# Attentions' last unit in the loop's order, second norm's roots first, second attention's first scores and exponential moved up

### What does this kernel compute?

```python
x = x + tanh(g_xattn[0]) * wkv(..., layernorm(x), ctx)
x = x + tanh(g_ffn[0]) * qlinear(silu(gate) * up)          # hidden width 704, norm 1 ahead of it
x = x + tanh(g_xattn[1]) * causal_attention(layernorm(x), ctx, ctx)   # 16 heads of 16: "attention 0"
x = x + tanh(g_ffn[1]) * mixture_of_experts(layernorm(x))   # 32 experts and a shared one
x = x + tanh(g_xattn[2]) * attention_int8(layernorm(x), ctx, ...)     # 16 heads of 16: "attention 1"
x = x + tanh(g_ffn[2]) * bit_linear(rms_norm(silu(bit_linear(x, w_gate)) * bit_linear(x, w_up)), w_down)
x = x + tanh(g_xattn[3]) * cached_attention(layernorm(x), ...)
x = x + tanh(g_ffn[3]) * quantized_gated_network(layernorm(x))
```

### Which lines change?

It touches six places. Norm 1 is no longer normalised in its first half between the updates of sequences 6 and 7, but whole after the last moments. ScalarE loads the table with silu by name behind norm 1's copies. The last unit of both attentions goes through banks 4 and 5, in the loop's order. In attention 1 the first scores are issued ahead of the second half's transposes, and on ScalarE and VectorE the second half's query rows are copied behind the first exponential and the second subtraction. GpSimd's last two rows of weights wait until VectorE has rounded four rows. Two `keep_busy` calls are changed: four matmuls instead of two, and a wait for one maximum fewer.

```diff
--- before.py
+++ after.py
@@ -764,7 +764,7 @@
                     rms(0)
                     pool.wait_ge(f2_scaled, 1)
                     rms(1)
-                    pool.wait_ge(f2_scaled, 2)
+                    pool.wait_ge(f2_rounded[1], PAIRS)
                 pool.wait_ge(f2_sq, b + 2)
                 nc.gpsimd.tensor_tensor(H2[:, b, :], H2[:, b, :], LNW[:], ALU.mult).then_inc(f2_weighted, 1)
 
@@ -884,6 +884,7 @@
             split_hi(1, FIRST_HALF)
             pair_folded(1)
             split_hi(1, SECOND_HALF)
+            nc.scalar.preload_act_table_set("silu_and_others")
             act.wait_ge(fold_stored, 2 * 16)
             def weights_back(first, end, bank):
 
@@ -932,25 +933,20 @@
                     nc.scalar.activation(AVT[:, u % 2], ps[:, 6, 0:2 * P], ACT.Copy).then_inc(at_avT, 1)
 
                 for s in range(2 * B + 2):
-                    if s == 2 * B:
-                        act.wait_ge(at_pT, 16 * a + s)
-                        act.wait_ge(at_av, 16 * a + s - 2)
-                        nc.scalar.activation(PT[:, (s - 1) % 2].rearrange("p h q -> p (h q)"),
-                                             ps[:, 0:2, :].rearrange("p b n -> p (b n)"), ACT.Copy).then_inc(at_evac, 1)
                     if s >= 2:
                         back_out(s - 2)
                     between(s)
-                    if 1 <= s < 2 * B:
+                    if 1 <= s <= 2 * B:
                         act.wait_ge(at_pT, 16 * a + s)
                         if s >= 3:
                             act.wait_ge(at_av, 16 * a + s - 2)
                         nc.scalar.activation(PT[:, (s - 1) % 2].rearrange("p h q -> p (h q)"),
                                              ps[:, 4:6, :].rearrange("p b n -> p (b n)"), ACT.Copy).then_inc(at_evac, 1)
-                    if s == 0 and a == 1:
-                        query_rows(1)
                     if s < 2 * B:
                         act.wait_ge(at_shift, 16 * a + s + 1)
                         nc.scalar.activation(EX[:, s % 2], EX[:, s % 2], ACT.Exp, scale=scale(s // 2)).then_inc(at_exp, 1)
+                    if s == 0 and a == 1:
+                        query_rows(1)
 
             def sum_w2(s):
 
@@ -1299,11 +1295,9 @@
             for b in range(B):
                 dve.wait_ge(y_psum, b + 1)
                 update(0, b, ps[:, 2 + b % 2, 0:C], TG[:, 0:1])
-                if b == B - 2:
-                    layer_norm(1, halves=(0,))
             last_moments(1)
 
-            layer_norm(1, halves=(1,))
+            layer_norm(1)
             split_lo(1)
 
             def weight_scales(cols):
@@ -1386,7 +1380,7 @@
                             dve.wait_ge(at_pT, 16 * a + s - 1)
                         nc.vector.tensor_tensor(EX[:, s % 2], sc, MX[:, s % 2].rearrange("p (h a) -> p h a", a=1).broadcast_to([P, HK, P]),
                                                 ALU.subtract).then_inc(at_shift, 1)
-                    if a == 1 and s == 0:
+                    if a == 1 and s == 1:
                         query_rows(1)
                     if s >= 2:
                         finish(s - 2)
@@ -1959,13 +1953,10 @@
                         last.then_inc(at_scores, 1)
                     if s == 0 and a == 0:
                         transpose_ln(2, SECOND_HALF, 6)
+                    if s == 0 and a == 1:
+                        transpose_ln(4, SECOND_HALF, 4, rounded, 0)
                     if s == 1 and a == 1:
                         queries_l2(1)
-                    if s == 2 * B:
-
-                        pe.wait_ge(at_exp, 16 * a + s)
-                        pe.wait_ge(at_shift, 16 * a + s - 1)
-                        transpose_probs(s - 1, 0)
                     if s >= 2:
 
                         if a == 0 and s < 4:
@@ -2100,7 +2091,6 @@
             keep_busy(7, rounded, 1)
             transpose_ln(4, FIRST_HALF, 0, rounded, 0)
             queries_l2(0)
-            transpose_ln(4, SECOND_HALF, 4, rounded, 0)
             pe.wait_ge(kv2_ready, KC * 2 + PAIRS)
             attention(1, LT, V2, False)
 
@@ -2150,8 +2140,8 @@
                             last = nc.tensor.matmul(ps[:, 2 * j + m, :], QT[:, k, b * P:(b + 1) * P],
                                                     WT2[:, m, k * HID2 + j * NB:k * HID2 + (j + 1) * NB], start=k == 0, stop=k == KC - 1)
                     last.then_inc(f2_psum, 1)
-            keep_busy(2, f2_h, 2 * B)
-            keep_busy(2, f2_amax, B)
+            keep_busy(2, f2_h, 2 * B, 4)
+            keep_busy(2, f2_amax, B - 1)
             keep_busy(2, f2_scaled, 1)
             for b in range(B + 1):
                 if b < B:
```

### Where does the old version spend its time?

How to read it: one execution, slowest core, us unless ns; L and a number is a source line. 1 busy time by engine, 2 the same in 40 slices (tenths; PEclk the granted TensorE clock), 3 DMA queues, 4 the chain that set the end, 5 groups by cost and what they waited for, 6 DMA issues and landing times.

```text
span 692.7 us, 10094 instructions
## 1 busy us (share of the span) xinstructions
PE 616.7 (89%) x3376; PEld 440.4 (64%) x3396; DVE 500.4 (72%) x880; ACT 341.9 (49%) x551; POOL 299.0 (43%) x263
## 2 busy tenths in 40 slices
PE   4997998998899999999999999997888776699776
PEld 3555765555477888888888888884455432477553
DVE  6997767898595666656575757557889698863796
ACT  3863353898433334333333334322676548534584
POOL 4001323333424666566566666653233256610154
PEclk9999999999799999999999999999999899899999
DMA  8820003500305333434333243101100000000001
GB/s 293 287 83 30 1 1 102 231 1 1 107 1 204 108 129 114 143 128 137 128 106 129 106 135 119 63 1 56 36 1 2 1 1 0 1 1 1 0 16 46
DMA packets 26936, 52.89 MB, mean 76 GB/s; under 512 B 3106, under 2 KB 15732, under 8 KB 26516
## 3 DMA queue, kind: packets, MB, share of 16 engines
q1 hardware_dynamic: 26900, 52.43, 22.0%
HBM read 49.66 MB, written 2.76 MB: 76 GB/s over the span
## 4 chain that ended last, share of the span: by engine, by line
PE 59%; DVE 17%; ACT 9%; issue 3%; POOL 1%; ACTq 0%; DVEq 0%; POOLq 0%
PE ps L2038 25%; PE ps L2047 13%; PE ps L1935 3%; ACT EX L953 3%; DVE EX L1387 2%; PE ps L1894 2%; DVE MX L1384 2%; PE ps L1881 2%; ACT PT L947 1%; PE ps L1956 1%; PE ps L2169 1%; DVE T L1722 1%; PE ps L1788 1%; PE ps L2150 1%; PE ps L1776 1%
## 5 line engine op out<-in xcount | busy, mean ns | idle before, releaser
L732 POOL TENSOR_TENSOR HE<-HE,CE 128x512 f32<-128x512 f32 x64 | 103.6, 1619 | 103.0 <-DVE HE L1500 96.9
L977 ACT ACTIVATE SGE<-ps 128x512 f32<-128x512 f32 x68 | 40.7, 598 | 158.9 <-PE ps L2038 158.9
L1500 DVE TENSOR_TENSOR HE<-SGE,ps 128x512 f32<-128x512 f32 x68 | 46.4, 682 | 83.8 <-ACT SGE L977 83.8
L2038 PE MATMUL ps<-LH,WH 128*128 128x512 f32 x272 | 84.0, 390 | 0.0
L2038 PE MATMUL ps<-LH,WL 128*128 128x512 f32 x272 | 83.8, 389 | 0.0
L2038 PE MATMUL ps<-LL,WH 128*128 128x512 f32 x272 | 83.7, 389 | 0.0
L1506 DVE TENSOR_TENSOR HLE<-HE,HHE 128x512 fp32r<-128x512 f32 x64 | 51.3, 802 | 15.2 <-ACT HHE L984 15.2
L2038 PEld LDWEIGHTS ps<-LH,WH 128*128 128x128 f32 x272 | 51.2, 188 | 10.8
L2038 PEld LDWEIGHTS ps<-LL,WH 128*128 128x128 f32 x272 | 51.1, 188 | 10.6
L2038 PEld LDWEIGHTS ps<-LH,WL 128*128 128x128 f32 x272 | 51.1, 188 | 10.6
L735 POOL TENSOR_TENSOR WL<-RAWE,WH 128x768 fp32r<-128x768 f32 x30 | 56.9, 1897 | 0.0
(11 more groups left out here) (331 smaller groups left out, 1286.0 us busy)
## 6 DMA issues: line engine op xcount, KB each, us to landing
CE<-comb SPq DMA_DIRECT2D x32, 512.0 KB, 3.9
RAWE<-in_moe SPq DMA_DIRECT2D x34, 384.0 KB, 4.3
W2F<-in_w SPq DMA_DIRECT2D x1, 3072.0 KB, 13.8
W2S<-in_w SPq DMA_DIRECT2D x8, 384.0 KB, 4.3
RAWGU<-in_wgu SPq DMA_DIRECT2D x1, 1408.0 KB, 6.3
X<-in_x SPq DMA_DIRECT2D x2, 512.0 KB, 4.0
CTXT<-in_ctxT SPq DMA_DIRECT2D x1, 1024.0 KB, 5.1
CTX<-in_ctx SPq DMA_DIRECT2D x1, 1024.0 KB, 8.5
```

The lines of the kernel that those rows point to most:

```text
L732: nc.gpsimd.tensor_tensor(HE[:, g], HE[:, g], CE[:, slot, g * NB:(g + 1) * NB], ALU.mult).then_inc(ce_done, 1)
L1500: nc.vector.tensor_tensor(HE[:, q], SGE[:, q], ps[:, 2 * q + 1, :], ALU.mult).then_inc(up_done, 1)
L2038: last = nc.tensor.matmul(ps[:, 2 * q + m, :], w[:, slot, (2 * m + k) * P:(2 * m + k + 1) * P], x[:, k, g * NB:(g + 1) * NB], start=n == 0 ...
```

### How long did it take before?

| what | value |
|---|---|
| time, median of 3 | 695.58 us |
| the profiled execution's own time | 694.67 us |
| its span | 692.7 us |
| PE busy | 616.7 us (89%) |
| DVE busy | 500.4 us (72%) |
| ACT busy | 341.9 us (49%) |
| POOL busy | 299.0 us (43%) |
| chain that ended last, by engine | PE 59%, DVE 17%, ACT 9%, issue 3% |
| mean granted clock of TensorE | 0.976 |
| granted clock, 168 to 177 us (end of attention 0) | 0.69 |
| granted clock, 543 to 553 us (end of attention 1) | 0.69 |
| granted clock, 592 to 602 us (bit-linear network, rounding) | 0.66 |

### What was expected?

No single engine was taken to bound it: at five seams TensorE waits for a chain of ScalarE, VectorE and GpSimd. 1.1 + 1.2 + 2.0 + 1.1 + 0.8 = 6.2 us off 695.6 gives 689.4; forecast 689.6, range 687.2 to 692.6.

### Faster or slower?

The kernel now needs 1.2% less time.

The changed kernel took 687.9 us (median of 4 runs, 685.6 to 688.82) against 695.2 us for the kernel before (4 runs); the ratio of the runs is 0.9884, 95% interval 0.9867 to 0.9902. By the ratio that is 8.1 us saved of 695.2 (6.8 to 9.2), a time of 687.1 us, a tenth of a microsecond under the range given; the median of the runs themselves lies inside it. The saving was forecast as 6.0 us.

What follows compares the result with a forecast made beforehand.

Steps and rivals of the forecast that it cites:

- the attentions' ends: Both attentions' last unit: in loop order unit 14's product fills TensorE's idle, last return 1.0 us earlier each, 2.0 us together.
- attention 1's start: Second attention's start: with scores and exponential first, the exponential leaves the chain of the second half's queries; 1.1 us.
- Norm 1 and the silu table: Before the first gated network: no early half norm, roots 2.1 us earlier, 1.1 us; table load into idle time, 1.2 us.
- The bit-linear network: Third gated network: first transposes start 2.1 us earlier, but row 7 and the first update bind; 0.8 us remains.
- The way to slower: Held GpSimd delays row 7 and updates over 2 us, attentions' last unit waits for unit 14: 697.2 us; slower 0.02.

### Why the direction was right and the size was short

**The whole.** The forecast was 6.0 us less; 8.1 us less was measured (ratio 0.9884, interval 0.9867 to 0.9902), 687.1 us by the ratio against a range that began at 687.2. The main cause is the attentions' ends: with the last unit put into the loop's order alone, the kernel took 691.36 us against 695.75, ratio 0.9928 (0.9904 to 0.9953), 5.0 of the 8.1 us. The rest is norm 1, the silu table and attention 1's start: with those parts alone it took 689.96 us against 695.27, ratio 0.9941 (0.9915 to 0.9966), 4.1 us. How much of these 4.1 us is the parts' own is less sure, as TensorE's clock was also higher at places that they don't touch (below).

**Norm 1 and the silu table: the sum right, the terms off both ways.** It was said that stopping VectorE for half a norm delays the second half's roots, worth 1.1 us, and that the table's load stands in TensorE's way, worth 1.2 us. Measured in the trace: 2.36 us together, but as 1.60 and 0.79, so that the sum came out is in part luck. The table's place gave less because a wait for a store of the folded weights, 0.49 us, came out from behind it.

**The attentions' ends: the path right, the size wrong.** This is the step that failed: the term of 2.0 us, where the new order alone measured 5.0 us (3.3 to 6.7). An attention works through 16 units, 0 to 15. It was said that unit 14's product with the values would fill TensorE's idle time, and that the last return would come 1.0 us earlier in each attention. From the last exponential to the last reciprocal the traces show 6.61 to 4.93 us and 6.77 to 5.02 us, 1.68 and 1.75 us. The order was followed through rightly, but with the durations in the trace of the kernel before, where the granted clock of these 9 us was 0.69 and 0.66, between TensorE's two levels of 1.2 and 2.4 GHz, behind idle times of 1.97 and 1.93 us. In the changed kernel it was 1.00. Unit 15's product then takes 0.63 us, not 1.06, and its return 0.44, not 0.69: 0.68 us more for each attention, which is nearly all that the traces have over the 1.0 us.

What made the clock higher stays open. With filler matmuls in the gap and the old order the durations were the short ones and attention 1's end took 5.66 us, but the time stayed at 695.18 against 695.75 us (0.9979 to 1.0005). And in the kernel in which only norm 1, the table and attention 1's start were changed, with the old order, no filler and gaps of 1.97 and 1.93 us, they were just as short: its ends took 6.27 and 5.66 us. So the slow clock does not belong to the old order as such; of two traces with it and no filler, one was slow at both ends and one at neither, while all five traces with the new order had ends of 4.92 to 5.02 us. Against the faster of the two old ends the new order saves 1.34 and 0.64 us, together the 2.0 us forecast; against the slower 3.4 us. The 5.0 us of the times are more than either, though their interval reaches down to 3.3; where the rest comes from is not shown. Another 1.05 us of the trace, between attention 0's end and norm 3's first copy, are no fixed gain: with the new order this stretch was 4.37 us in the changed kernel and 5.01 to 5.40 us in four others, with the old one 4.36, 4.70 and 5.42 us.

The Trainium skill, in "TensorE: Matmul & The Clock Gate", under "What's actually happening", says that the array's clock has just two rates and that the same kernel is caught at the slow one for a different number of matmuls from run to run. The traces agree: with an unchanged bit-linear network, the stretch from its last maximum to the next norm was 18.33 to 19.20 us in five kernels, its first sixteen transposes taking 2.74 to 3.62 us.

**Attention 1's start: right within its spread.** It was said that the first exponential would leave the chain of the second half's queries, worth 1.1 us. The changed kernel's trace shows 0.71 us, where TensorE reached the first transposes of the norm ahead of this attention 4.86 us after the normalising began instead of 4.01; with norm 1, the table and this start alone, and the transposes at 3.93 us, it is 1.54 us.

**The bit-linear network: the sign not borne out.** It was said that the first transposes would start 2.1 us earlier, that row 7 and the first update would bind, and that 0.8 us would remain. The first two came true: 2.97 us after the last maximum became 0.88, and TensorE then waited 2.64 us for the first update. That update had come 11.84 us after the last maximum and now came after 12.28, so of the head start nothing reached it. What was also missed is the work behind the wait: row 6's transposes took 1.91 us instead of 1.04, and the stretch grew from 18.41 to 19.94 us. With ten filler matmuls in that wait and nothing else changed it was 18.22 us and the transposes took 1.04, so the trace with the higher clock was 1.72 us shorter, though one trace of each kernel does not show that the filler raised it; without the hold of GpSimd it was 18.03 us, the wait 1.93 us, and the granted clock stayed at 0.97 or more. That is how the profiled executions went. The times don't resolve it: 0.9884 for the change, 0.9897 (0.9863 to 0.9931) with this network put back as before. Even the shortest of these traces, 18.03 us, keeps only 0.4 us of the 2.1 us head start against the 18.41 us of before, and in it TensorE waits for VectorE's rounding.

**The way to slower.** It was said that a GpSimd held until four rows are rounded might delay row 7 and the updates by over 2 us, and that the attentions' last unit might wait for unit 14. Neither came about: the first update was 12.28 us behind the last maximum with the hold and 11.82 us without, and unit 15's transposes start 1.20 us after the start of its exponential, as against 1.19 before.

### What carries over to other kernels?

When a gap on TensorE is closed, the durations read in and behind that gap may not be those of the new kernel, nor even those of the next execution of the old one: look at the granted clock of the stretch, and work the sum with each matmul's duration at 1.0 as well (here 0.63 for 1.06 us). The last unit of a software pipeline is best checked for which independent product of the unit before could run beside its exponential; here the special path that put the last unit first cost 5.0 us. And a head start given to an engine whose supplier is not faster turns into one longer wait: here 2.1 us of head start became a wait of 2.64 us, and the trace with slower matmuls behind it was 1.72 us longer than one with the clock up. Last, read the unchanged places of an experiment's trace too: here they showed that the clock had gone up where nothing had been done.

### What did the runs show of the hardware?

A VectorE operation on 128x4 elements took 2.43 us where it began within 0.04 us of a GpSimd multiplication of 128x1024 elements, and 0.29 us where GpSimd was held back: 2.42 or 2.43 us in all six kernels without the hold, 0.29 in both with it. By the Trainium skill, "SBUF — State Buffer", under "SBUF: two separate sides", the two engines share a pair of ports, which a GpSimd instruction, or a VectorE instruction of certain kinds (in a 2-port mode, or with two inputs in SBUF while GpSimd reads there), holds to its end while the other engine is blocked; the trace agrees, as 2.43 us are about one of GpSimd's two multiplications (4.67 us for two). Of which kind this operation is, no run here shows. The hold frees VectorE of this for the scales and for two rows, rounded in 1.42 us right behind them; but the last two rows came later, and the first update with them by 0.46 us.

An idle of 1.93 us on TensorE was followed by slower matmuls at attention 1's end in the kernel before (products of 1.06 us), and not in the same code with the same idle in another kernel (0.63 us), nor in the network without the hold. The length of the gap alone did not decide it in these traces.
